# Down product's last chunk in two products instead of three, and the next tile's z turned right behind h

## What was changed

On the last chunk of the down product, the 64 unused rows are given work: the upper half of the turned h's last chunk holds the low part of the lower half, and the high and low down weights of that chunk are repeated in their upper 64 rows. Two matmuls then take the place of three. To this end h's last 64 columns are written twice by VectorE, the low part of the last half chunk is subtracted in place, and two copies inside d_high and d_low repeat the weights' rows. Separately, z of the next tile is turned ahead of the gate product, right behind h, instead of behind it.

```diff
@@ sync engine, preparation of the weights
-            for i in range(4 + PIECES, NT):
+            tile(4 + PIECES)
+            sp.wait_ge(raw_out, 32 * PIECES)
+            for parts in (d_high, d_low):
+                last_chunk = parts.rearrange("p (e c d) -> p e c d", e=E, c=FC)[:, :, FC - 1, :]
+                sp.dma_start(last_chunk[FL:P], last_chunk[0:FL]).then_inc(twin_out, 16)
+            for i in range(5 + PIECES, NT):
                 tile(i)
...
-            sp.wait_ge(raw_out, 32 * PIECES)
+            sp.wait_ge(twin_out, 32)
@@ experts
-        hT = [sb(f"hT_{h}", [P, FC, P], F32R) for h in ("hi", "lo")]
+        hT = [sb("hT_hi", [P, FC, P], F32R), sb("hT_lo", [P, FC - 1, P], F32R)]
@@ tensor engine
             def turn_h(t):
-                pe.wait_ge(h_done, t + 1)
+                pe.wait_ge(h_done, 2 * t + 1)
                 for k in range(2):
-                    at_least(pe, hT_done, 2 * t)
+                    at_least(pe, hT_done, 3 * t)
                     for c in range(4 * k, min(4 * k + 4, FC)):
+                        if c == FC - 1:
+                            pe.wait_ge(h_done, 2 * t + 2)
...
-                pe.wait_ge(hT_done, 2 * t + 2)
+                pe.wait_ge(hT_done, 3 * t + 3)
...
-                for c in range(FC):
-                    last = product(YB[:, 0:D], [h[:, c, :] for h in hT],
-                                   (wd[:, bass.ds(e, 1), c, :].rearrange("p o n -> p (o n)"), dl[:, s, c, :]),
-                                   c == 0, c == FC - 1)
+                def weights(c):
+                    return wd[:, bass.ds(e, 1), c, :].rearrange("p o n -> p (o n)"), dl[:, s, c, :]
+
+                for c in range(FC - 1):
+                    product(YB[:, 0:D], [h[:, c, :] for h in hT], weights(c), c == 0, False)
+                for k, w in enumerate(weights(FC - 1)):
+                    last = mm(YB[:, 0:D], hT[0][:, FC - 1, :], w, False, k == 1)
                 last.then_inc(y_ready, 1)
...
                 else:
                     turn_h(t - 1)
-                gate(t, s)
                 if not last:
                     turn_z(t + 1, 1 - s)
+                gate(t, s)
                 up(t, s)
                 if not first:
                     down(t - 1, 1 - s)
@@ vector engine
                 V.tensor_tensor(hb[:, 0:F].rearrange("p (f n) -> p f n", f=2), sg[:, :, :], UB[:, :, 0:FH], ALU.mult
                                 ).then_inc(h_done, 1)
+                V.tensor_tensor(hb[:, F:FC * P], sg[:, 1, FH - FL:FH], UB[:, 1, FH - FL:FH], ALU.mult).then_inc(h_done, 1)
...
-                low(flat(hT[1][:, 4:FC, :]), HB[1][:, 0:2 * P], flat(hT[0][:, 4:FC, :]), hT_done)
+                low(hT[1][:, 4, :], HB[1][:, 0:P], hT[0][:, 4, :], hT_done)
+                low(hT[0][FL:P, FC - 1, :], HB[1][FL:P, P:2 * P], hT[0][FL:P, FC - 1, :], hT_done)
```

More of the change, by code:

```diff
@@ L34 @@
 NSLOT = (TOK * TOPK + E * (P - 1)) // P
-assert NSLOT % 2 == 1
+assert NSLOT % 2 == 1 and 2 * FL == P
 PIECE = 2 * D
@@ L234, in attend @@
         raw_in, raw_high, raw_low, raw_out = sem("raw_in"), sem("raw_high"), sem("raw_low"), sem("raw_out")
+        twin_out = sem("twin_out")
         par_in, con_in, ctl_in, pad_in = sem("par_in"), sem("con_in"), sem("ctl_in"), sem("pad_in")
@@ L1363, in experts @@
         g_ready, u_ready, silu_done, h_done = sem("g_ready"), sem("u_ready"), sem("silu_done"), sem("h_done")
-        hT_ready, zT_high, blank = sem("hT_ready"), sem("zT_high"), sem("blank")
+        hT_ready, zT_high = sem("hT_ready"), sem("zT_high")
         hT_high, hT_done = sem("hT_high"), sem("hT_done")
@@ L1443, in up @@
                 pe.wait_ge(uw_done, t + 1)
-                at_least(pe, h_done, t)
+                at_least(pe, h_done, 2 * t)
                 inner(UB, s, uw).then_inc(u_ready, 1)
@@ L1485, in _ @@
             pe.wait_ge(wd_in, 16 * E)
-            pe.wait_ge(blank, 1)
             tiles(pe, body)
@@ L1494, in silu @@
                 act.wait_ge(g_ready, t + 1)
-                at_least(act, h_done, t)
+                at_least(act, h_done, 2 * t)
                 nc.scalar.activation(sg[:, :, :], GB[:, :, 0:FH], ACT.Silu).then_inc(silu_done, 1)
@@ L1595, in _ @@
             dve.wait_ge(info_done, 1)
-            V.memset(hb[:, F:FC * P], 0.0).then_inc(blank, 1)
             split_gate(0, 0)
```

## The program it belongs to

```python
logits = xf @ w_router.T
top_w, sel = jax.lax.top_k(logits, TOP_K)          # 2 of 8 experts
top_w = jax.nn.softmax(top_w, axis=-1)
gates = jnp.zeros((T, E)).at[jnp.arange(T)[:, None], sel].add(top_w)
out = jnp.zeros_like(xf)
for e in range(E):                                  # HIDDEN 256, INTER 704
    h = jax.nn.silu(xf @ w_gate[e]) * (xf @ w_up[e])
    out = out + gates[:, e:e + 1] * (h @ w_down[e])
```

## Baseline

| what | before |
|---|---|
| time, median of 3 runs | 1527.64 us (1525.33 to 1528.3) |
| the profiled execution's own time | 1529.16 us |
| its span in the profile | 1527.2 us |
| mean granted TensorE clock | 0.969 |
| TensorE busy (matmuls) | 1422.5 us, 93% |
| VectorE busy | 1125.5 us, 74% |
| ScalarE busy | 1000.9 us, 66% |
| GpSimd busy | 838.1 us, 55% |

### Profiler output for the unedited kernel

The page is one execution under the profiler, slowest core; times in us unless marked ns, Lnnn a source line. Parts: engine busy times, 40 slices in busy tenths (PEclk is TensorE's granted clock), DMA queues, the critical chain, the costliest instruction groups (busy, mean ns, idle before and its releaser), DMA issues.

```text
span 1527.2 us, 53971 instructions
## 1 busy us (share of the span) xinstructions
PE 1422.5 (93%) x15668; PEld 1294.9 (85%) x15669; DVE 1125.5 (74%) x3967; ACT 1000.9 (66%) x2482; POOL 838.1 (55%) x1401
## 2 busy tenths in 40 slices
PE   6969999999999999999999999649999999999997
PEld 5858888888888888888888888449999999999997
DVE  3647777777777777777777777557877787787775
ACT  4726766767766766766766676237777777677674
POOL 4514655655655655565565554226665666566554
PEclk9969999999999999999999999569999999999999
DMA  5302544554333343343343331425555555556554
GB/s 187 81 12 81 167 140 130 165 159 128 110 103 90 98 114 90 88 119 88 97 117 86 87 81 41 180 78 160 143 162 140 155 145 160 138 144 161 137 141 111
DMA packets 102009, 183.81 MB, mean 120 GB/s; under 512 B 19392, under 2 KB 61376, under 8 KB 101792
## 3 DMA queue, kind: packets, MB, share of 16 engines
q1 hardware_dynamic: 86272, 164.35, 35.2%
q0 software_dynamic: 15680, 18.76, 7.0%
HBM read 152.63 MB, written 31.13 MB: 120 GB/s over the span
## 4 chain that ended last, share of the span: by engine, by line
PE 72%; DVE 8%; issue 6%; ACT 2%; DMA 2%; POOL 1%; POOLq 1%; DVEq 0%; ACTq 0%; SPq 0%
PE m L412 12%; PE k L412 10%; PE y_p L1420 9%; PE v_p L412 9%; PE up_p L1420 8%; PE gate_p L1420 8%; PE sc L412 7%; PE pt L471 5%; PE ht_p L1459 3%; DVE dtv L976 2%; DMA par<-zbuf,gi 2%; ACT wd L735 1%; PE m L493 1%; PE z_p L1426 1%; DVE kT L868 1%
## 5 line engine op out<-in xcount | busy, mean ns | idle before, releaser
L735 ACT ACTIVATE wd<-wd,nmx 128x257 f32<-128x257 f32 x512 | 254.7, 499 | 100.6 <-DVE nmx L879 97.2
L879 DVE CUSTOM_DVE_ANT_0 wd<-sc,wd 128x257 f32<-128x257 f32 x512 | 187.3, 422 | 56.1 <-PE sc L412 45.8
L1622 POOL DMA_INDIRECT out<-par,oi x71 | 113.5, 1599 | 146.7 <-ACT par L1528 146.1
L1249 POOL TENSOR_TENSOR ctx_lo<-wd,ctx_hi 128x516 fp32r<-128x516 f32 x128 | 165.3, 1291 | 48.9 <-ACT ctx_hi L711 44.1
L711 ACT ACTIVATE wd<-pt 128x512 f32<-128x512 f32 x256 | 151.5, 592 | 57.9 <-PE pt L471 57.7
L471 PE MATMUL pt<-con,wd 128*128 128x128 f32 x1024 | 161.0, 280 | 3.0 <-ACT wd L735 0.7
L412 PE MATMUL k<-ctx_hi,wkh 128*128 128x256 f32 x512 | 158.2, 309 | 1.4 <-POOL ctx_lo L1249 1.4
L412 PE MATMUL v_p<-wvh,ctx_hi 128*128 128x256 f32 x512 | 158.0, 309 | 0.5 <-ACT y L711 0.5
L1499 ACT ACTIVATE uw_hi<-wu 128x1408 fp32r x71 | 98.3, 1385 | 85.1 <-PE up_p L1420 84.8
L1610 POOL COPY oi<-par 128x4 int32 x71 | 148.2, 2088 | 0.0
L1557 DVE TENSOR_TENSOR uw_lo<-wu,uw_hi 128x1408 fp32r<-128x1408 f32 x71 | 115.4, 1626 | 41.2 <-ACT uw_hi L1499 41.2
(11 more groups left out here) (197 smaller groups left out, 4662.2 us busy)
## 6 DMA issues: line engine op xcount, KB each, us to landing
dl<-d_low SPq DMA_DIRECT2D x71, 768.0 KB, 4.4
wd<-in_ctx SPq DMA_DIRECT2D x128, 258.0 KB, 2.8
wd<-in_mask SPq DMA_DIRECT2D x512, 32.1 KB, 1.8
wd<-in_wd SPq DMA_DIRECT2D x24, 256.0 KB, 3.0
d_high<-wd SPq DMA_DIRECT2D x24, 256.0 KB, 2.0
d_low<-wd SPq DMA_DIRECT2D x24, 256.0 KB, 2.3
wd<-d_high SPq DMA_DIRECT2D x8, 768.0 KB, 9.1
wg<-in_wg SPq DMA_DIRECT2D x8, 704.0 KB
```

Of the source, the lines that this page charges most:

```text
L735: nc.scalar.activation(pr[:, g, :], sm[:, g, :], ACT.Exp, bias=nmx[:, g:g + 1], scale=-1.0, accum_out=rsum[:, g:g + 1]).then_inc(exp_done, 1)
L879: V.tensor_tensor_reduce(sm[:, g, :], SC[g][:, 0:S], msk[:, b, :], -1.0, 3.0e38, ALU.add, ALU.min, nmx[:, g:g + 1]).then_inc(max_done, 1)
L1249: G.tensor_tensor(ctx_lo[:, b % 2], ctx[:, b], ctx_hi[:, b % 2].bitcast(F32), ALU.subtract).then_inc(lo_done, 1)
L1622: G.indirect_dma_start(outd[:, :], bass.IndirectOffsetOnAxis(oi[:, s, 1:2].bitcast(U32), 0), yb[:, s, :], None, compute_op=ALU.add).then_i ...
```

## A guess before measuring

TensorE was taken to bound the expert stage at 6.88 us a tile; the reordering would make it 7.8, about 0.92 us more by some 69 tiles, 63 us slower: 1591 us, range 1570 to 1622.

## Timing with the edit

Change in run time: +2.2%.

| what | before | after |
|---|---|---|
| time, median of 5 runs | 1527.64 us | 1562.09 us (1560.02 to 1563.18) |
| ratio after to before, 95% interval | | 1.022 (1.0205 to 1.0234) |
| span of the profiled execution | 1527.2 us | 1558.8 us |
| mean granted TensorE clock | 0.969 | 0.969 |

The kernel became 34.45 us slower, about half of the 63 us that were forecast.

A forecast was written before the change was run, and what follows sets the result against it.

The forecast's parts named there:

- TensorE bounds the stage: Expert stage: TensorE works nearly without a pause, its turnings and products taking 6.88 us a tile for 71 tiles.
- The loop over two tiles: Down product, scatter, gather, z, gate and up: with z turned ahead of gate, 15.6 us for two tiles, 7.8 for one.
- the landing of 3.9 us: Gather of z: its data lands about 3.9 us after the start, read where TensorE waits for it.
- the term for z: Turning of z after its gather has landed: 0.3 us in the sum for two tiles.
- The data comes barely in time: Gather before the change: z is turned 3.94 us after the gather starts, against about 3.9 us of landing.
- the removed matmuls are worth 8.4 us, 1519 us alone: Down product: one of eighteen matmuls fewer saves some 0.12 us a tile, 8.4 us in all, giving 1519 us alone.
- the clock might fall with waits on every other tile: TensorE's granted clock: drops like the 0.70 seen after a longer gather wait might come again, making it worse than forecast.
- The strongest way to the other side: Gather issued and landing about 1.9 us sooner after the scatter, no wait arising: 1519 us; chance of faster 0.05.

The follow-up runs named there:

- the two products alone: Kernel after with z turned behind gate as before, last chunk of the down product in two matmuls: 1528.04 us against 1529.84 for the kernel before.

## Afterwards

### Why the prediction had the direction and not the size

The kernel became 34 us slower because the gather of the next z hangs, through GpSimd's queue, on the down product of two tiles ago, and turning z ahead of the gate product takes away the slack that this path had. With the reordering alone the kernel before went from 1529.84 to 1567.09 us; with the gather issued one tile sooner the whole change took 1510.76 us.

- **That TensorE bounds the stage** held for the kernel before: a tile was 6.88 us of matmuls end to end, and 6.75 us with the two products alone.
- **The loop over two tiles** was forecast at 5.5 to the start of the gather, 3.9 for its landing, 0.3 for z, 1.93 + 1.93 + 2.02 for gate, up and down, 15.6 us. The trace after has 5.47 (1339.48 to 1344.95), 2.73, 0.55 to the end of z, 1.92, 1.92 and 2.04: 14.66 us. Every term but one is within 0.25 us.
- **The step that failed is the landing of 3.9 us.** It was read where TensorE was seen waiting for a gather, and from 1030 to 1480 us of the kernel before that happens only to gathers that start late. Such a one started 0.74 us ahead of a 768 KB load of low weights and landed in 3.89 us. The usual gather landed in 2.73 us in the kernel before too, as the landing events of its trace show for the gather at 1317.35 us, whose load follows 1.52 us behind. In the kernel after, the one on the chain of waits starts about 1.4 us ahead of its load and lands in 2.74. The Trainium skill, page "DMA: Bandwidth & Descriptors", section "Queues, rings and completion order", says that each DMA engine takes turns between the queues that have work, packet by packet. The landings agree with that: in the kernel with the two products alone, a gather started 0.58 us ahead of a load landed in 5.25 us, and the one at the same place with the loads left out in no more than 3.03. That an exceptional landing was taken for the usual one makes 1.2 us in two tiles, about 0.6 us by 69 tiles, 40 us too much; the 0.25 us by which the term for z was short gives back some of it.
- **"The data comes barely in time"** was wrong for the same reason. The 3.94 us between gather and turning before was a distance, not a landing: 1.2 us of it was slack. Turning z 1.93 us sooner cost the part beyond that slack.
- **That the removed matmuls are worth 8.4 us, 1519 us alone,** held for the undisturbed tile and failed for the kernel: with the two products alone it took 1528.04 against 1529.84 us. With a shorter tile the late gathers met the loads sooner (at one of them a landing of 5.25 us in place of 3.89, and a loss of 3.9 us in place of 1.0). With the loads of low weights left out as well the time was 1514.49.
- **That the clock might fall with waits on every other tile** did not come: in the kernel after, waits of about 1 us left the granted clock at 1.00 from 1330 to 1400 us, and the one wait of 4.36 us was followed by 0.50. Both kernels average 0.969.
- **The strongest way to the other side**, a gather issued and landing about 1.9 us sooner with the new order so that no wait arises, did not come: from the end of a down product to the start of the gather it is 5.47 us after and 5.52 before, and the landing is 2.73 us in both.

### What to carry to other kernels

When work is moved to an earlier place, follow its input back through every queue: a gather that stands behind a scatter of an older result carries that result's whole path with it, here a loop of two tiles. Gathering one tile sooner gave more here (1510.76 us) than either order of the turning (1528.04 and 1562.09 us). A latency read only where someone waited for it is the latency of the exceptions; the distance between issue and use in the undisturbed part bounds it from above, and the two should be compared before either goes into a sum. A saving on the bounding engine is kept only if what runs beside it does not collide sooner in the shorter period.

### What the runs showed of the hardware

- A gather of 128 rows of 1 KB landed mostly 2.7 to 2.9 us after its start on GpSimd, in the tiles whose rows differ. On the chain of waits, tile 33 and the last tiles took 3.60 to 3.63 us in the changed kernel without the loads of low weights, and 3.77 to 3.92 in the kernel after. By the reference's choice of experts tile 33 has 2 real rows and 126 of padding, and tiles 67 to 70 padding alone, and all padding rows read row 0. Tiles 14 and 66, with 70 and 57 rows of padding, lie between: 3.10 and 3.04 us in the kernel after. That reading one row over and over is the cause is argued from this match; no run changed it.
- GpSimd's copies of 128x4 elements took 1.7 to 2.2 us in the undisturbed tiles and 0.18 us at single places: at 1315.27 us in the kernel after, in a stretch in which VectorE was busy for 0.27 of 5 us, but also at 1137.91 us with the gather one tile sooner, while VectorE worked. They are part of the 5.47 us of the loop. What makes them long or short stays open.
- GpSimd sometimes starts a gather 0.8 to 1.3 us later than usual, shown as "issue" in its timeline, at 1140, 1189, 1294 and 1415 us in the kernel before, which are the gathers of tiles 19, 26, 41 and 58; in the kernel after the same four start late. What holds it stays open.
